# Linear attention on eight cores: scores over one head's 64 rows, and the states of two heads on the diagonal of one buffer

## Chip, cores and metric

One Trainium2 chip, all 8 of its cores. Every core runs the same program on its own share of the tokens. The metric is device time in microseconds, that of the slowest core, as the median of several executions.

## What is computed

The kernel is eight sublayers, each of the form x = x + layernorm(f(layernorm(x))), with f in turn: differential attention, a gated FFN, band attention, a shared-expert FFN, **linear attention**, an expert FFN, causal attention and a small local transformer of six layers. The change concerns the fifth alone:

```
qkv = (x @ w_qkv).reshape(b, t, 3, H, D)          # H = 16 heads of D = 64
q, k, v = qkv[:, :, 0], qkv[:, :, 1], qkv[:, :, 2]
gate = sigmoid((x @ w_gate).reshape(b, t, H, D))
q, k = elu(q) + 1, elu(k) + 1
k_cum = cumsum(k, axis=1)
kv = cumsum(k[..., None, :] * v[..., :, None], axis=1)
numerator = einsum('bthj,bthij->bthi', q, kv)
denominator = einsum('bthj,bthj->bth', q, k_cum)
out = numerator / (denominator[..., None] + 1e-6) * gate
return out.reshape(b, t, H * D) @ w_out
```

## The kernel before

A core holds 512 tokens (`TOK`) as four tiles of 128, and 128 model columns. Every sublayer is a block in which each engine runs its own list of instructions, ordered by semaphores; blocks follow one another through barriers. Before a sublayer, `norm` puts the turned, normalised input into `xnT` (128 model rows by 512 tokens). All data are f32; one f32 matmul is recorded as two MATMUL and two LDWEIGHTS instructions.

`linear_attention` goes over eight pairs of heads. A pair has 2 x 64 = 128 feature rows, head 0 on partitions 0-63, head 1 on 64-127. The cumulative sums are done by chunks of one tile: inside a tile through masked scores (`inner`), between tiles through a state of 64 x 65 for each head and tile (65 = `VW`, 64 values and a column of ones that yields the denominator). For a pair p, PE does:

- `project_turned`: K and Q for the next pair, turned, each one matmul of 512 columns (L749, L751). ACT makes exp(min(x, 0)) from them in two steps (L847, L849), DVE adds max(x, 0): keys into `kT` (L890), queries into `qz` (L898).
- `turn_keys`: three transposes of `kT` (L770), copied by ACT into `keys` (L855).
- `score`: for each tile, keys by queries for both heads at once (L780). `qz` has a half for each head with the other head's 64 rows at zero, so a contraction over all 128 rows gives the scores of one head. One matmul has 256 columns, 128 for each head. Two tiles go into each of two PSUM banks.
- `project` for V (L759), copied by ACT into `vals` (L861).
- `outer_products`: keys by values of both heads for three tiles, 130 columns (L790).
- `project` for the gates (L759), tanh on ACT (L868).
- `project_out` of the pair before the last (L823), accumulated over all pairs in one bank.
- `outputs`: for each tile and head, `inner` by `vals` (L802) and, except in the first tile, `qz` by `state` (L804), 65 columns each, accumulated on the same place of PSUM.
- `turn_outputs` of the pair before (L814), copied by ACT into `attT` (L874).

DVE does, in this order: `weigh` of the pair before (L930 to L937: denominator, gate, division), key features (L890), `mask` of the scores into `inner` (L906, two instructions), `add_states` (L917 and twice L920: the running sum of the outer products, both heads side by side, with a drain between two steps), query features (L898, two instructions of 64 partitions).

Scores wait until the pair before is weighed, as they use the same banks. Outputs wait for both masks and for the states. POOL is used at the start only: three memsets (L735, L737, L739) set the zero halves of `qz` and fill `vals` with ones, and PE waits for the semaphore `zeroed` before the first matmul of the block.

Two other places of the kernel are used for comparison. In `diff_attention`, L319 multiplies over 32 rows at a time, groups of rows in turn, into different banks; L339 is a full transpose and L331 multiplies probabilities by values. In the local transformer, L1584 multiplies over 64 rows, with 32 weight columns.

Of the kernel before, what the change touches and what calls it, by code (L numbers as in the profile page):

```python
# [20 lines left out]
ALU = mybir.AluOpType  # L21
# [3 lines left out]
P = 128  # L25
# [3 lines left out]
TOK = 512  # L29
TILES = TOK // P  # L30
# [656 lines left out]
def linear_attention(core, w):  # L687
# [8 lines left out]
    HEADS, HD = 16, 64  # L696
    PAIRS = HEADS // 2
    INNER = HEADS * HD
    VW = HD + 1
    K_BANK, Q_BANK, V_BANK, G_BANK, SCORES, TURN_BANK = 0, 1, 2, 3, 4, 7  # L700
    with ExitStack() as ctx:
        def sb(n, shape, dt=F32):
            return ctx.enter_context(nc.sbuf_tensor(f"la_{n}", shape, dt))

        relu = sb("relu", [P, 2, TOK])
        expo = sb("expo", [P, 2, TOK])
        kT = sb("kT", [P, 2, TOK])
        qz = sb("qz", [P, 2, 2, TOK])
        vals = sb("vals", [P, 2, TILES, 2, VW])
        gate = sb("gate", [P, 2, TILES, P])  # L710
        keys = sb("keys", [P, TILES - 1, P])
        inner = sb("inner", [P, TILES, 2, P])
        state = sb("state", [P, TILES, 2 * VW])
        rden = sb("rden", [P, 2, 2, 2])
        att = sb("att", [P, 2, TILES, 2, HD])
# [3 lines left out]
        S = namedtuple("Semaphores", names)(*[core.sem(f"la_{n}") for n in names])  # L719
        ps = core.ps  # L720
        block = ctx.enter_context(nc.Block())

        def exists(p):
            return 0 <= p < PAIRS

        def tile(t):
            return slice(t * P, (t + 1) * P)

        def outputs_ps(b):

            return ps[:, SCORES + b, 0:4 * VW].rearrange("p (t h c) -> p t h c", t=2, h=2)

        @block.gpsimd
        def _(pool):
            pool.memset(qz[0:HD, :, 1], 0.0)  # L735
            pool.drain()
            pool.memset(qz[HD:P, :, 0], 0.0)  # L737
            pool.drain()
            pool.memset(vals[:], 1.0).then_inc(S.zeroed, 1)  # L739

        @block.tensor
        def _(pe):
            def project_turned(p):

                if not exists(p):
                    return

                pe.wait_ge(S.k_ready, p)
                pe.matmul(ps[:, K_BANK, :], w.w_qkv[:, INNER + p * P:INNER + (p + 1) * P], core.xnT[:], start=True, stop=True).then_inc(S.k_psum, 1)  # L749
                pe.wait_ge(S.q_ready, p)  # L750
                pe.matmul(ps[:, Q_BANK, :], w.w_qkv[:, p * P:(p + 1) * P], core.xnT[:], start=True, stop=True).then_inc(S.q_psum, 1)  # L751

            def project(p, bank, weights, taken, done):

                if not exists(p):
                    return
                pe.wait_ge(taken, p)
                for t in range(TILES):
                    last = pe.matmul(ps[:, bank, tile(t)], core.xnT[:, tile(t)], weights[:, p * P:(p + 1) * P], start=True, stop=True)  # L759
                last.then_inc(done, 1)  # L760

            def turn_keys(p):
                if not exists(p):
                    return
                pe.wait_ge(S.k_ready, p + 1)

                if p >= 2:
                    pe.wait_ge(S.attT_ready, p - 1)
                for t in range(TILES - 1):
                    last = pe.transpose(ps[:, TURN_BANK, tile(t)], kT[:, p % 2, tile(t)], core.ident)  # L770
                last.then_inc(S.k_turned, 1)

            def score(p):
                if not exists(p):
                    return
                pe.wait_ge(S.q_ready, p + 1)

                pe.wait_ge(S.weighed, p)
                for t in range(TILES):
                    last = pe.matmul(ps[:, SCORES + t // 2, t % 2 * 2 * P:(t % 2 + 1) * 2 * P], kT[:, p % 2, tile(t)], qz[:, p % 2, :, tile(t)],  # L780
                                     start=True, stop=True)
                last.then_inc(S.scored, 1)

            def outer_products(p):
                if not exists(p):
                    return
                pe.wait_ge(S.keys_ready, p + 1)
                pe.wait_ge(S.v_ready, p + 1)
                for t in range(TILES - 1):
                    last = pe.matmul(ps[:, TURN_BANK, t * 2 * VW:(t + 1) * 2 * VW], keys[:, t], vals[:, p % 2, t].rearrange("p h c -> p (h c)"),  # L790
                                     start=True, stop=True)
                last.then_inc(S.outer_psum, 1)

            def outputs(p):
                if not exists(p):
                    return
                pe.wait_ge(S.masked, 2 * p + 2)
                pe.wait_ge(S.state_ready, p + 1)
                for t in range(TILES):
                    for h in range(2):  # L800
                        dst = outputs_ps(t // 2)[:, t % 2, h]
                        last = pe.matmul(dst, inner[:, t, h], vals[:, p % 2, t, h], start=True, stop=(t == 0))  # L802
                        if t:
                            last = pe.matmul(dst, qz[:, p % 2, h, tile(t)], state[:, t, h * VW:(h + 1) * VW], start=False, stop=True)  # L804
                last.then_inc(S.out_psum, 1)

            def turn_outputs(p):
                if not exists(p):
                    return
                pe.wait_ge(S.weighed, p + 1)  # L810

                pe.wait_ge(S.state_ready, min(p + 2, PAIRS))
                for t in range(TILES):
                    last = pe.transpose(ps[:, TURN_BANK, tile(t)], att[:, p % 2, t].rearrange("p h c -> p (h c)"), core.ident)  # L814
                last.then_inc(S.att_turned, 1)

            def project_out(p):
                if not exists(p):
                    return
                pe.wait_ge(S.attT_ready, p + 1)  # L820
                for t in range(TILES):

                    last = pe.matmul(core.y_ps[:, t], attT[:, tile(t)], w.w_out[:, p * P:(p + 1) * P], start=(p == 0 and t == 0), stop=(p == PAIRS - 1),  # L823
                                     skip_group_check=True)
                last.then_inc(S.y_psum, 1)

            pe.wait_ge(w.loaded, 16)
            pe.wait_ge(S.zeroed, 1)
            for p in range(-1, PAIRS + 2):
                project_turned(p + 1)  # L830
                turn_keys(p)
                score(p)
                project(p + 1, V_BANK, w.w_qkv[:, 2 * INNER:], S.v_ready, S.v_psum)
                outer_products(p)
                project(p + 1, G_BANK, w.w_gate, S.gate_ready, S.g_psum)
                project_out(p - 2)
                outputs(p)
                turn_outputs(p - 1)
# [46 lines left out]
        def _(dve):  # L885
# [6 lines left out]
            def query_features(p):  # L892
                if not exists(p):
                    return
                dve.wait_ge(S.q_exp, p + 1)
                for h in range(2):
                    half = slice(HD * h, HD * (h + 1))
                    last = dve.scalar_tensor_tensor(out=qz[half, p % 2, h], in0=ps[half, Q_BANK, :], scalar=0.0, in1=expo[half, 1], op0=ALU.max, op1=ALU.add)  # L898
                last.then_inc(S.q_ready, 1)

            def mask(p):
                if not exists(p):
                    return
                dve.wait_ge(S.scored, p + 1)
                for b in range(2):
                    dve.tensor_tensor(inner[:, 2 * b:2 * b + 2].rearrange("p t h q -> p (t h) q"), ps[:, SCORES + b, :].rearrange("p (a q) -> p a q", q=P),  # L906
                                      core.t.upper.unsqueeze(1).broadcast_to([P, 4, P]), ALU.mult).then_inc(S.masked, 1)

            def add_states(p):

                if not exists(p):
                    return
                dve.wait_ge(S.outer_psum, p + 1)
                for t in range(1, TILES):
                    src = ps[:, TURN_BANK, (t - 1) * 2 * VW:t * 2 * VW]
                    if t == 1:
                        last = dve.tensor_copy(state[:, t], src)  # L917
                    else:
                        dve.drain()
                        last = dve.tensor_tensor(state[:, t], state[:, t - 1], src, ALU.add)  # L920
                last.then_inc(S.state_ready, 1)

            def weigh(p):
# [1273 lines left out]
```

## Time and profile before

| | |
|---|---|
| median of 3 executions | 828.0 us (827.07 to 828.9) |
| profiled execution | 824.25 us |
| its span on the slowest core | 821.8 us (cores: 812.6 to 821.8) |
| PE busy | 657.2 us, 80% |
| DVE busy | 495.6 us, 60% |
| ACT busy | 375.6 us, 46% |
| POOL busy | 220.4 us, 27% |

All times of instructions are from the profiled execution, on core 3, in microseconds from the start of the span. The profiled execution's own time is 2.5 us over its span. Engines: PE is TensorE's matmul, PEld its weight load (which overlaps with PE), DVE is VectorE, ACT is ScalarE, POOL is GpSimd. PEclk is the granted clock of TensorE, where 1.00 is 2.4 GHz and 0.50 is 1.2 GHz.

### The profile page before, as it was taken

Reading aid. Unit: us, or ns where it says so; the run is one execution under the profiler, and the core shown is the slowest. Engines: PE = TensorE matmul, PEld = TensorE weight load, DVE = VectorE, ACT = ScalarE, POOL = GpSimd, SP = SyncE. Lnnn points to the kernel's source line nnn. Section 1 sums busy time; section 2 is a strip of 40 time slices with the busy share of each in tenths; the row PEclk is TensorE's granted clock in tenths of the full one; section 3 lists DMA queues with packets and bytes.
Section 4 is the critical chain, followed back from the end, with each engine's and each line's share of the span. In section 5 each row is a group of like instructions: output and inputs, shape, how many; then the busy total and the mean of one; then the engine's idle time right before and its main releaser. Section 6 shows DMA issues by size and latency. Waiting matters only on the chain. (4 is left out here: it accounts for less than half of the span.)

```text
span 821.2 us, 20549 instructions; the slowest of 8 cores (812.6 to 821.8 us)
## 1 busy us (share of the span) xinstructions
PE 657.2 (80%) x8490; PEld 450.9 (55%) x8490; DVE 495.6 (60%) x1096; ACT 375.6 (46%) x686; POOL 220.4 (27%) x189
## 2 busy tenths in 40 slices
PE   4965542999859959993569798899989899899873
PEld 2333331888845636661236566666656666666673
DVE  4453444555545456765457677777767777777832
ACT  4642322544223236552235355555555555555532
POOL 3001112000010032100345445325445444444400
PEclk8777775999979979997689899999999999999986
DMA  6960000000000000000001302303221230310100
GB/s 187 331 221 1 0 0 1 2 1 1 1 1 0 1 0 1 2 1 1 0 20 28 108 22 85 108 21 80 72 63 28 85 102 20 91 24 15 28 15 10
DMA packets 9307, 36.53 MB, mean 44 GB/s; under 512 B 2048, under 2 KB 2560, under 8 KB 7296
## 3 DMA queue, kind: packets, MB, share of 16 engines
q1 hardware_dynamic: 9216, 35.24, 14.6%
q8 instruction: 67, 1.10, 0.6%
q14 instruction: 24, 0.20, 0.1%
HBM read 26.38 MB, written 0.20 MB: 32 GB/s over the span
## 5 line engine op out<-in xcount | busy, mean ns | idle before, releaser
L1474 POOL TENSOR_TENSOR lt_qb<-lt_qa,lt_qb 128x1024 f32<-128x1024 f32 x36 | 84.9, 2358 | 182.3 <-DVE lt_qb L1839 182.3
L1530 PE MATMUL ps<-w_layer,lt_xT 128*128 128x512 f32 x144 | 79.5, 661 | 5.2 <-ACT lt_xT L1708 4.3
L140 POOL TENSOR_SCALAR x<-x,shift 128x128 f32<-128x128 f32 x24 | 14.1, 603 | 257.1 <-DVE mv L89 257.1
L1479 POOL TENSOR_TENSOR lt_rot<-lt_qb,lt_rr 128x1024 f32<-128x1024 f32 x36 | 68.4, 1901 | 34.3 <-ACT lt_rr L228 30.7
L1819 DVE TENSOR_REDUCE lt_ss<-lt_sq 128x16 f32<-128x1024 f32 x36 | 43.7, 1215 | 37.9 <-ACT lt_sq L1715 37.9
L1715 ACT ACTIVATE lt_sq<-ps 128x1024 f32<-128x1024 f32 x36 | 36.9, 1025 | 61.7 <-PE ps L1530 61.7
L1540 PE MATMUL ps<-tables,lt_rot 128*128 128x128 f32 x288 | 41.1, 288 | 16.8 <-POOL lt_rot L1479 16.8
L1540 PEld LDWEIGHTS ps<-tables,lt_rot 128*128 128x128 f32 x288 | 34.4, 149 | 32.4 <-POOL lt_rot L1479 29.9
L148 PE MATMUL ps<-tables,xn 128*128 128x128 f32 x28 | 9.0, 465 | 53.0 <-DVE xn L132 53.0
L1839 DVE TENSOR_TENSOR lt_qb<-ps,lt_rope 128x512 f32<-128x512 f32 x72 | 46.0, 681 | 0.0
L1174 PE MATMUL ps<-ca_kT,ca_qz 128*128 128x384 f32 (+3 forms) x128 | 44.1, 448 | 0.9 <-POOL ca_qz L1163 0.9
L1836 DVE TENSOR_TENSOR lt_qa<-ps,lt_rope 128x1024 f32<-128x1024 f32 x36 | 43.9, 1220 | 0.0
L1246 ACT ACTIVATE ca_pr<-ps,ca_top 128x512 f32<-128x512 f32 (+3 forms) x64 | 31.2, 527 | 25.4 <-DVE ca_top L1271 24.8
L1552 PE MATMUL ps<-w_layer,lt_xT 128*64 128x512 f32 x144 | 41.3, 656 | 1.8 <-DVE lt_qT L1387 1.8
L1271 DVE TENSOR_REDUCE ca_top<-ps 128x1 f32<-128x512 f32 (+3 forms) x64 | 29.1, 486 | 21.5 <-PE ps L1177 20.7
L1584 PE MATMUL ps<-lt_kT,lt_qT 64*32 64x64 f32 (+1 forms) x2688 | 35.2, 217 | 8.5 <-issue 7.7
L1633 PE MATMUL ps<-w_layer,lt_attT 128*128 128x128 f32 x288 | 36.8, 281 | 5.4 <-ACT lt_attT L1760 5.4
L1633 PEld LDWEIGHTS ps<-w_layer,lt_attT 128*128 128x128 f32 x288 | 33.6, 192 | 9.4 <-ACT lt_attT L1760 9.4
L1584 PEld LDWEIGHTS ps<-lt_kT,lt_qT 64*32 64x32 f32 x2688 | 29.0, 106 | 17.8 <-issue 16.6
L1530 PEld LDWEIGHTS ps<-w_layer,lt_xT 128*128 128x128 f32 x144 | 25.8, 209 | 22.2 <-issue 14.5
L148 PEld LDWEIGHTS ps<-tables,xn 128*128 128x128 f32 x28 | 5.1, 182 | 56.4 <-DVE xn L132 48.2
L1610 PE MATMUL ps<-lt_vals,lt_prT 64*32 64x64 f32 x2304 | 32.0, 225 | 4.0 <-issue 4.0
(279 smaller groups left out, 1544.6 us busy)
## 6 DMA issues: line engine op xcount, KB each, us to landing
w_layer<-in_layers SPq DMA_DIRECT2D x6, 1600.0 KB, 9.0
w_layer<-in_layers SPq DMA_DIRECT2D x6, 1152.0 KB, 6.9
lt_vals<-lt_vals SPq DMA_DIRECT2D x36, 128.0 KB
lt_vals<-lt_vals SPq DMA_DIRECT2D x60, 64.0 KB
w_sublayer<-in_weights SPq DMA_DIRECT2D x1, 3076.0 KB, 27.4
w_sublayer<-in_weights SPq DMA_DIRECT2D x1, 2560.0 KB, 19.7
tables<-in_tables SPq DMA_DIRECT2D x1, 1681.0 KB, 11.6
w_sublayer<-in_weights SPq DMA_DIRECT2D x1, 576.0 KB, 5.3
```

The source lines that it names most:

```text
L1174: pe.matmul(ps[:, c, col:col + (t + 1) * P], qz[:, 2 * (pair % 2) + h, t * P:(t + 1) * P], kT[:, 0:(t + 1) * P], start=True, stop=False, s ...
L1474: pool.tensor_tensor(qb[:, c], qa[:, c], qb[:, c], ALU.add)
L1479: pool.tensor_tensor(rot[:, c].rearrange(heads, c=HD), qb[:, c].rearrange(heads, c=HD), rr[:, c].unsqueeze(2).broadcast_to([P, HEADS, HD]) ...
L1530: last = pe.matmul(ps[:, a, :], turned_input(n), weights(n).qkv[:, a * BANK:(a + 1) * BANK], start=True, stop=True)
L1540: last = pe.transpose(ps[:, 2 * c + p // 4, (p % 4) * P:(p % 4 + 1) * P], rot[:, c, p * P:(p + 1) * P], core.ident[:])
L1552: last = pe.matmul(ps[64 * odd:64 * odd + 64, pair, :], turned_input(n)[:, KEYS * pair:KEYS * (pair + 1)], weights(n).qkv[:, 2 * INNER + o ...
L1584: last = pe.matmul(ps[own:own + WIN, 4 + odd, p * KEYS + at:p * KEYS + at + keys.stop - keys.start], qT[h, n % 2, p, own:own + WIN], kT[h, ...
L1633: last = pe.matmul(ps[:, 6, 0:D], attT[:, p], weights(n).wo[:, p, :], start=(p == 0), stop=(p == PAIRS - 1))
L1715: act.activation(sq[:, c], ps[:, 2 * c:2 * c + 2, :].rearrange(flat), ACT.Square).then_inc((S.q_squared, S.k_squared)[c], 1)
L1819: dve.tensor_reduce(ss[:, c], sq[:, c].rearrange(heads, c=HD), AX_X, ALU.add)
L1836: dve.tensor_tensor(qa[:, c].rearrange(heads, c=HD), src, r[:, 2 * c, t].unsqueeze(1).broadcast_to([P, HEADS, HD]), ALU.mult)
L1839: last = dve.tensor_tensor(qb[:, c].rearrange(heads, c=HD)[:, :, a], src[:, :, o], r[:, 2 * c + 1, t, a].unsqueeze(1).broadcast_to([P, HEA ...
```

## The change

The zero-padded queries `qz` give way to plain turned queries `qT`. Scores are made for each head by its own 64 rows: two matmuls of 128 columns for each tile in place of one of 256, head h into bank `SCORES + h`. `inner` has its heads outermost to match, and each of the two mask instructions handles one head.

The states of a pair lie on the diagonal of `state`: head 0 on rows 0-63 and columns 0-64, head 1 on rows 64-127 and columns 65-129; the rest is zero. One matmul of 130 columns over all 128 rows therefore gives the state's part of both heads' outputs. It is issued first, and the two products with `inner` are accumulated on top. `add_states` adds each head's part by an instruction of its own, 64 x 65. The query features are one instruction. POOL sets the off-diagonal parts of `state` to zero (two memsets of 64 x 260) and only the ones columns of `vals` to one (16 elements on each partition).

```diff
-        qz = sb("qz", [P, 2, 2, TOK])
+        qT = sb("qT", [P, 2, TOK])
...
-        inner = sb("inner", [P, TILES, 2, P])
+        inner = sb("inner", [P, 2, TILES, P])
...
+        def own(h):
+            return slice(HD * h, HD * (h + 1))
...
-            pool.memset(qz[0:HD, :, 1], 0.0)
-            pool.drain()
-            pool.memset(qz[HD:P, :, 0], 0.0)
-            pool.drain()
-            pool.memset(vals[:], 1.0).then_inc(S.zeroed, 1)
+            for h in range(2):
+
+                pool.memset(state[own(h), :, (1 - h) * VW:(2 - h) * VW], 0.0)
+                pool.drain()
+            pool.memset(vals[:, :, :, :, HD:VW], 1.0).then_inc(S.zeroed, 1)
...
                 for t in range(TILES):
-                    last = pe.matmul(ps[:, SCORES + t // 2, t % 2 * 2 * P:(t % 2 + 1) * 2 * P], kT[:, p % 2, tile(t)], qz[:, p % 2, :, tile(t)],
-                                     start=True, stop=True)
+                    for h in range(2):
+                        last = pe.matmul(ps[:, SCORES + h, tile(t)], kT[own(h), p % 2, tile(t)], qT[own(h), p % 2, tile(t)], start=True, stop=True)
...
                 for t in range(TILES):
+                    if t:
+                        pe.matmul(outputs_ps(t // 2)[:, t % 2].rearrange("p h c -> p (h c)"), qT[:, p % 2, tile(t)], state[:, t, :],
+                                  start=True, stop=False, skip_group_check=True)
                     for h in range(2):
-                        dst = outputs_ps(t // 2)[:, t % 2, h]
-                        last = pe.matmul(dst, inner[:, t, h], vals[:, p % 2, t, h], start=True, stop=(t == 0))
-                        if t:
-                            last = pe.matmul(dst, qz[:, p % 2, h, tile(t)], state[:, t, h * VW:(h + 1) * VW], start=False, stop=True)
+                        last = pe.matmul(outputs_ps(t // 2)[:, t % 2, h], inner[:, h, t], vals[:, p % 2, t, h],
+                                         start=(t == 0 and h == 0), stop=True, skip_group_check=True)
...
-                for h in range(2):
-                    half = slice(HD * h, HD * (h + 1))
-                    last = dve.scalar_tensor_tensor(out=qz[half, p % 2, h], in0=ps[half, Q_BANK, :], scalar=0.0, in1=expo[half, 1], op0=ALU.max, op1=ALU.add)
-                last.then_inc(S.q_ready, 1)
+                dve.scalar_tensor_tensor(out=qT[:, p % 2], in0=ps[:, Q_BANK, :], scalar=0.0, in1=expo[:, 1], op0=ALU.max, op1=ALU.add).then_inc(S.q_ready, 1)
...
-                for b in range(2):
-                    dve.tensor_tensor(inner[:, 2 * b:2 * b + 2].rearrange("p t h q -> p (t h) q"), ps[:, SCORES + b, :].rearrange("p (a q) -> p a q", q=P),
+                for h in range(2):
+                    dve.tensor_tensor(inner[:, h], ps[:, SCORES + h, :].rearrange("p (a q) -> p a q", q=P),
                                       core.t.upper.unsqueeze(1).broadcast_to([P, 4, P]), ALU.mult).then_inc(S.masked, 1)
...
                 for t in range(1, TILES):
-                    src = ps[:, TURN_BANK, (t - 1) * 2 * VW:t * 2 * VW]
-                    if t == 1:
-                        last = dve.tensor_copy(state[:, t], src)
-                    else:
+                    if t > 1:
                         dve.drain()
-                        last = dve.tensor_tensor(state[:, t], state[:, t - 1], src, ALU.add)
+                    for h in range(2):
+                        rows, cols = own(h), slice(h * VW, (h + 1) * VW)
+                        src = ps[rows, TURN_BANK, (t - 1) * 2 * VW + h * VW:(t - 1) * 2 * VW + (h + 1) * VW]
+                        if t == 1:
+                            last = dve.tensor_copy(state[rows, t, cols], src)
+                        else:
+                            last = dve.tensor_tensor(state[rows, t, cols], state[rows, t - 1, cols], src, ALU.add)
                 last.then_inc(S.state_ready, 1)
```

## Rows read from the trace of the kernel before

**Rows 1.** Spans and granted TensorE clock of the cores: the slowest one

```profile
core 3: 821.8 us, clock 0.904
```

**Rows 2.** Busy time of each engine in stretches: first and last of five

```profile
165.00:175.00 10.00, 10.00 (x74) 8.79 (x73) 6.02 (x14) 4.50 (x8) 0.00 (x0) 1.00 0.00 0
...
205.00:215.00 10.00, 10.00 (x74) 8.79 (x73) 5.38 (x14) 3.94 (x8) 0.00 (x0) 1.00 0.00 0
```

**Rows 3.** Timeline of PE, one middle pair: start, duration, engine, line, operands

```profile
183.73 0.78 PE L802 MATMUL ps<-la_vals,la_inner 128*128 128x65 f32 x6
...
186.81 0.61 PE L814 MATMUL ps<-tables,la_att 128*128 128x128 f32 x4
...
187.25 1.02 PE L749 MATMUL ps<-xnT,w_sublayer 128*128 128x512 f32 x2
...
188.11 1.02 PE L751 MATMUL ps<-xnT,w_sublayer 128*128 128x512 f32 x2
...
189.30 1.89 PE L780 MATMUL ps<-la_qz,la_kT 128*128 128x256 f32 x8
...
191.03 1.05 PE L759 MATMUL ps<-w_sublayer,xnT 128*128 128x128 f32 x8
```

**Rows 4.** Timeline from 180 to 189 us: masks, outer products, states, weighing

```profile
180.59 1.29 DVE L906 TENSOR_TENSOR la_inner<-ps,tables 128x512 f32<-128x512 f32 x2 [0.89 <-PE ps L780]
...
181.28 0.84 PE L790 MATMUL ps<-la_vals,la_keys 128*128 128x130 f32 x6
...
181.95 1.05 PE L759 MATMUL ps<-w_sublayer,xnT 128*128 128x128 f32 x8
182.15 0.29 DVE L917 COPY la_state<-ps 128x130 f32<-128x130 f32 x1 [0.28 <-PE ps L790]
182.52 0.66 DVE L920 TENSOR_TENSOR la_state<-la_state,ps 128x130 f32<-128x130 f32 x2
...
183.62 0.75 PEld L802 LDWEIGHTS ps<-la_vals,la_inner 128*128 128x128 f32 x6
...
188.35 0.69 DVE L937 TENSOR_TENSOR la_att<-la_att,la_rden 128x512 f32<-128x512 f32 x1
```

**Rows 5.** Other stages: timelines of PE and PEld, a group, a stretch

```profile
40.93 0.95 PE L319 MATMUL ps<-da_qz,da_kT 32*128 32x256 f32 x16
41.81 0.85 PE L331 MATMUL ps<-da_probs,da_vals 128*32 128x384 f32 x8
42.59 0.66 PE L339 MATMUL ps<-tables,da_outT 128*128 128x128 f32 x4
43.18 1.14 PE L319 MATMUL ps<-da_qz,da_kT 32*128 32x512 f32 x8
44.25 0.86 PE L331 MATMUL ps<-da_probs,da_vals 128*32 128x256 f32 x16
...
40.93 0.76 PEld L319 LDWEIGHTS ps<-da_qz,da_kT 32*128 32x128 f32 x16 [0.84 <-issue]
...
L1584 PE MATMUL ps<-lt_kT,lt_qT 64*32 64x64 f32 x1728 | 34.5, 227 | 6.5 <-issue 6.5
...
41.00:42.00 1.00, 1.00 (x20) 0.84 (x24) 0.29 (x1) 0.10 (x1) 0.00 (x0) 1.00 1.00 341
```

**Rows 6.** Timeline: POOL's memsets and the first projection

```profile
0.77 0.10 POOL L2060 MEMSET rms_eps<- 128x1 f32 x1
...
135.61 0.94 POOL L735 MEMSET la_qz<- 64x1024 f32 x1 [0.71 <-POOLq L119]
...
138.81 2.04 PE L749 MATMUL ps<-xnT,w_sublayer 128*128 128x512 f32 x2 [3.86 <-POOL la_vals L739]
```

**Rows 7.** Who waited for whom, 137 to 237 us: total, times, longest

```profile
PE ps L802 <- DVE la_state L920: 1.5, 3, 0.8
```

**Rows 8.** Busy time and clock in stretches: core 3, then core 4

```profile
144.00:145.00 1.00, 1.00 (x7) 1.00 (x6) 0.99 (x2) 0.68 (x2) 0.00 (x0) 0.51 0.00 0
...
140.00:141.00 1.00, 1.00 (x4) 0.41 (x3) 0.00 (x0) 0.93 (x2) 0.00 (x0) 0.77 0.00 0
```

## Prediction, made before the changed kernel was run

> **What bounds the kernel now.** I read the clocks of the cores first: core 3 ends last, at 821.8 us with a granted clock of 0.904 [rows 1], and no core is far from it, so I read core 3. The change touches one sublayer, linear attention, so I looked for its stage and asked which engine is full there. It begins at 135.6 us with the first memset [rows 6]. In the middle of it, in each stretch of 10 us from 165 to 215, PE is busy for all of it, DVE for 5.4 to 6.0 us and ACT for 3.9 to 4.5, POOL for none, at full granted clock [rows 2]. The end of the stage is therefore set by how much PE has to do for each of eight head pairs. The last pair is different: nothing is left to fill PE with, and PE waits for DVE's states [rows 7].
>
> The timeline of one pair in the middle gives the terms [rows 3]: outputs from 183.73 to 186.81 (3.08 us, 28 instructions, an f32 matmul being two), turned outputs 0.44, K and Q projection 1.72 (two of 188.11 - 187.25), turned keys 0.33 (the rest up to 189.30), scores from 189.30 to 191.03 (1.73 us, 8 instructions), V projection 0.89. With the outer products (6 instructions at 0.11, from 181.28 to 181.95 [rows 4]), the gates and the output projection (0.89 each, as V) that is 10.6 us a pair.
>
> **Outputs.** The 28 instructions start 3.08/28 = 0.110 us apart, though each streams 65 columns. The outer products stream 130 columns and start (181.95 - 181.28)/6 = 0.112 apart [rows 4]. So width up to 130 is free here, and number counts. The change replaces the six state products of 65 columns by three of 130: 28 instructions become 22, 6 x 0.11 = **0.66 us a pair, 5.3 us over eight**. Their other ordering (state first, the two inner ones on top) adds no instruction. Bounds: nothing reads slower than L790's 0.112 at this width, so the term lies within 0.6 and 0.7 a pair, unless accumulating on top of another instruction's 130 columns stalls. Both kinds of product already accumulate onto one another in before, at the same pace, so I price that at nothing.
>
> **Scores.** Before: 8 instructions of 128 rows and 256 columns in 1.73 us, 0.216 each [rows 3]. After: 16 of 64 rows and 128 columns. Width says 0.108 each, 1.73 in a row: no gain at all, if they run one after another. They alternate between rows 0-63 and rows 64-127, in two banks. Whether two such halves run at once, this stage of the trace does not show, but differential attention does, with quarters [rows 5]: eight instructions L319 of 32 rows and 512 columns start at 43.18 and the next kind at 44.25, so 1.07 us. One such instruction of 512 columns at full height takes 188.11 - 187.25 = 0.86 for two, 0.43 each [rows 3], so eight in a row would be 3.4 us. Two on each of four row groups are 0.86, and 0.21 is left. Sixteen of them, half 256 and half 128 wide, take 41.81 - 40.93 = 0.88; in a row they would be 8 x 0.216 + 8 x 0.11 = 2.6, and in four groups 0.65, with 0.23 left. So groups overlap fully, and leaving the mode costs about 0.22. Entering it: four full transposes L339 take 43.18 - 42.59 = 0.59 where four cost 0.44, so 0.15. For the new scores: two groups with 8 instructions of 0.108 each are 0.86, plus 0.22 and 0.15, 1.23. Saved: 1.73 - 1.23 = **0.50 us a pair, 4.0 over eight**. Bounds: 0.87 a pair if entering and leaving cost nothing (7.0), and a loss of 16 x 0.11 + 0.37 - 1.73 = 0.40 a pair if nothing overlaps (-3.2). I take 0.50, since the row it comes from is the same kind of work in the same kernel. In the local transformer, 1728 instructions of 64 rows and 64 columns keep PE busy for 34.5 us, 20 ns each [rows 5]: the half-height groups overlap as well, though there the columns are split too.
>
> The number of weight loads in the scores doubles. In differential attention 16 loads of 32 rows and 128 columns are over in 0.76 us, 48 ns apart [rows 5]. The Trainium skill ("TensorE: Matmul & The Clock Gate", LDWEIGHTS) says that a load's time goes by its columns and not by its rows, about 107 ns for 128 columns; by that alone, 16 loads would fill 1.7 us and the score term would be nothing or a loss. The same page (Part 3, The mechanism) lets loads of different row groups overlap, and the trace agrees with this second rule. "TensorEngine Tiling (Array Packing)" (Key Properties) says that a switch of the tiling mode drains TensorE; the 0.15 and 0.22 above agree.
>
> **Memsets.** PE has to wait for `zeroed`: the first of three memsets begins with the block at 135.61, and the first projection starts at 138.81, after 3.86 us of waiting for POOL [rows 6]. PE could not start before the block, so at about 135.6. POOL's price goes with elements: 0.94 for 1024, 0.10 for one [rows 6]. For the new 4 x 65 = 260 that is 0.10 + 0.84 x 260/1024 = 0.31, and about 0.11 for 16 ones. The three old ones fill 138.81 - 135.61 = 3.20 with 3 x 0.95 of work, so 0.12 goes to each drain or hand-over. Ready at 135.61 + 2 x 0.43 + 0.11 + 0.1 = 136.7: **2.1 us**. Bounds: 3.2 if POOL were free, 1.0 if the strided memsets over the state cost a full 0.95. How long PE then works at the low clock (1.2 GHz) varies: core 3 starts at 138.81 and still has 0.51 in 144:145, core 4 has 0.77 in 140:141 already [rows 8]. An earlier start moves this within such bounds; that is plus or minus 2 us on one core, zero on average.
>
> **VectorE.** The query features become one instruction of 128 partitions in place of two of 64 (one instruction of 512 columns saved, 0.69 us by L937 [rows 4]), hidden in both kernels behind the outputs on PE. The states become six instructions of 64x65 for three of 128x130. An instruction of 512 columns takes 0.69 (L937), one of 130 takes 0.29 (L917) [rows 4]: 1.05 ns a column, so 65 columns give 0.22. The second of two without a drain between them may start some 0.08 before the first ends (two masks L906 take 1.29 for 2 x 0.69). So 3 x 0.36 + 2 x 0.08 = 1.24 against 182.52 + 0.66 - 182.15 = 1.03: +0.2. At worst six at 0.291: 1.9, +0.87. What waits: the outputs on PE. In the middle, states are ready at 183.18, and PE comes to the outputs at 183.62, so 0.44 covers the 0.2. The output projection is that cover; without it (pairs 0 and 1) and in the last pair PE waits for L920 already, 1.5 us in three waits [rows 7]. There the 0.2 shows in full: **-0.6 us**. Worst case: -0.9 for those three and 0.43 on each of the other five, -4.8.
>
> Two other waits have little cover. Scores wait for the weighing of the pair before, which ends at 188.35 + 0.69 = 189.04 [rows 4], and the first score product is at 189.30 [rows 3]. Neither end moves: between outputs and scores PE does the same work. The outer products wait for the keys that ACT copies while PE is at the scores; PE gets there 0.5 us earlier, still after scores and V projection, some 2.1 us. ACT and DVE have slack of four microseconds a pair and more [rows 2], and lose about one.
>
> **Sum.** 5.3 + 4.0 + 2.1 - 0.6 = 10.8 us. The profiled execution took 824.25 (span 821.8, so 2.5 lies around it), the median of the runs is 828.0, 0.45% above it. The stages behind follow one another through barriers, so the gain is kept to the end: 824.25 becomes about 813.4, and the median 828.0 - 10.8 = **817.2 us**. About 0.2% (1.7 us) is what a measurement can tell from nothing.
>
> **Rivals.**
> First, the two halves do not overlap. For: in this stage nothing is split by rows; the loads double. Against: [rows 5]. Then the scores lose 3.2 in place of gaining 4.0: 10.8 - 7.2 = 3.6, **824.4 us**. Chance 0.10. The rule of the Trainium skill on load time ("TensorE: Matmul & The Clock Gate", LDWEIGHTS) would give the same when read alone.
> Second, the states become the bound. Six short instructions at 0.29, after the drains, end behind the output projection: -4.8 for -0.6, so 6.6 us, **821.4**. For: the cover is only 0.44. Against: short instructions are cheaper than long ones in the rows. Chance 0.12.
> Third, on the other side: the clock. With half-height work and more gaps, TensorE would fall to its low level (1.2 GHz) inside the stage. Work that takes x us at the high clock takes 2x at the low one, so the gain of 10.8 is used up once 10.8 us of work (a bit more than one pair) run low; three pairs, 28 us of work, would give 828.0 - 10.8 + 28 = **845 us**. For: the low clock does occur right ahead, with PE idle [rows 8]. Against: in differential attention, where the quarter-height work is done, the clock is 1.00 in 41:42, with PE full [rows 5]. Chance 0.03.
> Fourth, the memsets alone work out and the outputs are stalled by the accumulation, so that 22 products take what 28 took: 10.8 - 5.3, **822.5**. Chance 0.05.
> My forecast: 0.70, with its own range of 814 to 820, from the costs of mode switches (+3, -2), memsets (1 either way) and the clock's rise.
>
> The range of all: 813.8 to 822.6, which leaves out the serial scores and the clock, and ends at the low side where switches are free and the start is lucky. Faster 0.94, same 0.03 (a serial score with a bad start), slower 0.03.
>
> **What the new profile would show.** Outputs: 22 PE instructions, about 2.4 us from first to next kind. Scores: 16, with 1.2 us to the first V product; 1.7 or more would be the first rival. First projection at 136.7, not 138.8. States on DVE some 1.24 us in all, and no wait of PE for them in the middle pairs; such waits in all eight would be the second. PE busy all the time from the third pair to the seventh, with a period of 10.6 - 1.16 = 9.5 us, at clock 1.00; anything less is the third. I am wrong if the period shrinks by less than 0.7.

## The result, and the profile after

Over 19 executions of each, side by side, the kernel before takes 828.77 us in the median and the changed one 819.11: 9.7 us less, with a ratio of 0.9881 and a 95% interval of 0.9864 to 0.9898. Forecast were 817.2 us, 10.8 less; of the 1.9 us between 817.2 and 819.11, 0.8 is the kernel before, which took 828.0 when the forecast was made. In some executions (most of experiment 1, where cores 0 and 1 of the profile show a clock of 0.81) one die runs at a lower granted clock whatever the kernel is: ratios and intervals leave these out, medians do not, and so the length of the stage carries the argument.

The two profiled executions differ by 3.9 us only (824.25 and 820.33), where the forecast had 10.8 (down to 813.4). The rest of the kernel makes that difference: outside the stage, the slowest core takes 724.3 us before (core 3, mean clock 0.904) and 731.1 in the changed kernel (core 4, 0.899), while core 2 of the same execution is done after 804.3 us, at 0.913. One profiled execution cannot show the gain in the total; the stage can.

The stage can be read to a tenth of a microsecond: from the start of the first memset to the start of the last output projection. One line of before (core 3) and one of the changed kernel (core 4, its slowest) give the end; the columns are the shortest, median and longest duration in ns, and the first and last start in us.

```profile
L823 PE MATMUL ps<-w_sublayer,la_attT x64: 273/275/377, 172.2 to 233.1; 128*128 128x128 f32 x64
```

```profile
L827 PE MATMUL ps<-w_sublayer,la_attT x64: 273/275/377, 167.9 to 223.4; 128*128 128x128 f32 x64
```

With the first memset at 135.61 [rows 6] and at 136.02 (below), the stage was 97.5 us long and is 87.4. The median over the eight cores goes from 97.5 to 87.5. So 10.0 us are gained in the stage, and the total shows 9.7, with an interval of 8.5 to 11.3: within that, nothing is given back behind it. The cores of one execution differ by more than a tenth, 96.7 to 97.9 before and 87.4 to 88.0 now, mostly by when the granted clock rises in the first pair.

The start of the stage in the changed kernel, timeline of POOL and PE:

```profile
136.02 0.74 POOL L740 MEMSET la_state<- 64x260 f32 x2 [0.71 <-POOLq L119]
136.88 0.13 POOL L742 MEMSET la_vals<- 128x16 f32 x1
137.11 2.05 PE L752 MATMUL ps<-xnT,w_sublayer 128*128 128x512 f32 x2 [1.75 <-POOL la_vals L742]
```

The first projection follows the first memset by 1.09 us, where it was 3.20 [rows 6].

One middle pair of it on core 4, in order of time:

```profile
181.51 1.02 PE L752 MATMUL ps<-xnT,w_sublayer 128*128 128x512 f32 x2
...
183.23 0.49 PE L773 MATMUL ps<-tables,la_kT 128*128 128x128 f32 x3
...
183.65 1.16 PE L784 MATMUL ps<-la_qT,la_kT 64*128 64x128 f32 x16
...
184.74 1.16 PE L762 MATMUL ps<-w_sublayer,xnT 128*128 128x128 f32 x8
184.86 1.29 DVE L907 TENSOR_TENSOR la_inner<-ps,tables 128x512 f32<-128x512 f32 x2 [0.27 <-PE ps L784]
185.74 0.84 PE L793 MATMUL ps<-la_vals,la_keys 128*128 128x130 f32 x6
...
186.61 0.46 DVE L922 COPY la_state<-ps 64x65 f32<-64x65 f32 x2 [0.46 <-PE ps L793]
187.15 0.98 DVE L924 TENSOR_TENSOR la_state<-la_state,ps 64x65 f32<-64x65 f32 x4
187.30 1.06 PE L827 MATMUL ps<-w_sublayer,la_attT 128*128 128x128 f32 x8
...
188.28 0.63 PE L807 MATMUL ps<-la_vals,la_inner 128*128 128x65 f32 x4
188.74 0.44 PE L804 MATMUL ps<-la_state,la_qT 128*128 128x130 f32 x2
...
190.75 0.60 PE L818 MATMUL ps<-tables,la_att 128*128 128x128 f32 x4
...
191.19 1.02 PE L752 MATMUL ps<-xnT,w_sublayer 128*128 128x512 f32 x2
```

Scores go from 183.65 to 184.74: 1.09 us for 16 instructions, where 8 took 1.73 [rows 3]. Around them some of it is lost: three turned keys and the switch take 0.42 (183.23 to 183.65; 0.33 before), and the first V projection behind them 1.00 (184.74 to 185.74; 0.89 before). Net, 1.73 - 1.09 - 0.09 - 0.11 = 0.44 us a pair. Outputs take 190.75 - 188.28 = 2.47 us, 0.112 for each of 22 (3.08 for 28 before); without the wait described next they take 2.40 (experiment 4). Adding the states takes 187.15 + 0.98 - 186.61 = 1.52 us, where it was 1.03 [rows 4], and they are complete at 188.13; the outputs start at 188.28, 0.98 after the output projection began, where eight such products need 0.89. So PE waits a little under 0.1 us for states in the middle as well. The next K projection comes 191.19 - 181.51 = 9.68 us after the last one (10.64 before, so 0.96 less).

PE is still the full engine there, at full clock, in the two stretches that hold this pair:

```profile
175.00:185.00 10.00, 10.00 (x85) 8.57 (x82) 5.92 (x17) 4.74 (x10) 0.00 (x0) 1.00 0.00 0
185.00:195.00 10.00, 10.00 (x84) 8.63 (x84) 6.10 (x17) 4.81 (x9) 0.00 (x0) 1.00 0.01 2
```

And the list of waits shows what grew, for 137 to 233 us (total, times, longest):

```profile
PE ps L807 <- DVE la_state L924: 2.8, 3, 1.1
```

It was 1.5 us in three waits [rows 7]. The first of the three waits, in pair 0:

```profile
147.98 1.05 PE L762 MATMUL ps<-w_sublayer,xnT 128*128 128x128 f32 x8
149.84 0.63 PE L807 MATMUL ps<-la_vals,la_inner 128*128 128x65 f32 x4 [0.81 <-DVE la_state L924]
```

A wait costs more than the idle time given with it. Eight such products of L762 take 0.89 us when the next kind follows at once, so the outputs are late by 149.84 - 147.98 - 0.89 = 0.97 us for an idle time of 0.81.

### The profile page after: what moved, and what is told of

It reads as the page before. It is cut to its first block and busy times, and to the rows that moved or that the text cites. A ratio compares the mean times of both kernels' runs of the same rounds, so it can differ in the third digit from the quotient of the medians.

```text
span 818.5 us, 20579 instructions; the slowest of 8 cores (804.3 to 818.5 us)
## 1 busy us (share of the span) xinstructions
PE 650.3 (79%) x8488; PEld 443.4 (54%) x8506; DVE 493.7 (60%) x1112; ACT 375.1 (46%) x686; POOL 218.4 (27%) x189
## 5 line engine op out<-in xcount | busy, mean ns | idle before, releaser
L1534 PE MATMUL ps<-w_layer,lt_xT 128*128 128x512 f32 x144 | 82.2, 681 | 4.3 <-ACT lt_xT L1712 4.3
L1544 PEld LDWEIGHTS ps<-tables,lt_rot 128*128 128x128 f32 x288 | 36.2, 154 | 31.6 <-POOL lt_rot L1483 27.0
L1637 PE MATMUL ps<-w_layer,lt_attT 128*128 128x128 f32 x288 | 39.0, 291 | 5.4 <-ACT lt_attT L1764 5.4
L1637 PEld LDWEIGHTS ps<-w_layer,lt_attT 128*128 128x128 f32 x288 | 35.7, 202 | 9.5 <-ACT lt_attT L1764 9.5
L226 ACT ACTIVATE lt_sd<-lt_sd 128x1 f32<-128x1 f32 x18 | 3.6, 203 | 69.6 <-DVE lt_sd L1897 69.6
```

Source lines behind the costliest of these rows:

```text
L1534: last = pe.matmul(ps[:, a, :], turned_input(n), weights(n).qkv[:, a * BANK:(a + 1) * BANK], start=True, stop=True)
L1544: last = pe.transpose(ps[:, 2 * c + p // 4, (p % 4) * P:(p % 4 + 1) * P], rot[:, c, p * P:(p + 1) * P], core.ident[:])
L1637: last = pe.matmul(ps[:, 6, 0:D], attT[:, p], weights(n).wo[:, p, :], start=(p == 0), stop=(p == PAIRS - 1))
```

## Experiments

Twelve runs were made, in three sets of four: nine new kernels, and three of the kernels once more. "Period" is the distance between two K projections in the middle of the stage; "stage" the median over the cores of one profiled execution.

| kernel | period, us | stage, us |
|---|---|---|
| before | 10.64 | 97.5 |
| changed | 9.68 | 87.5 |
| split scores alone, in the kernel before | 10.20 | 93.4 |
| full-height scores | 10.18 | 91.95 |
| one head after the other | 10.23 | 91.75 |
| whole states | 9.53 | 85.5 |
| state products by head | 10.36 | 94.4 |
| states last | 9.58 | 83.6 |
| memsets waited for later | 9.68 | 87.0 |
| states last and memsets later | as states last | 83.15 |
| memsets later, in the kernel before | 10.64 | 94.3 |

**1. The split scores alone**

```diff
-                    last = pe.matmul(ps[:, SCORES + t // 2, ...], kT[:, p % 2, tile(t)], qz[:, p % 2, :, tile(t)], ...)
+                    for h in range(2):
+                        own = slice(HD * h, HD * (h + 1))
+                        last = pe.matmul(ps[:, SCORES + h, tile(t)], kT[own, p % 2, tile(t)], qz[own, p % 2, h, tile(t)], start=True, stop=True)
```

> The kernel before, with the scores alone changed: each head over its own 64 rows, 16 instructions in two banks, head by head. Queries stay zero-padded, states, outputs and memsets stay as before. Theory (the halves run side by side): the scores fall from 1.73 to about 1.1 us a pair, of which some 0.2 goes for entering and leaving the mode, so 0.44 a pair: 3.5 us in all, 0.996 of the time before. Rival (the whole gain is that of outputs and memsets; 16 loads in a row cost what 8 wide products cost): no gain or a loss of up to 3 us, 1.000 to 1.004.

The stage is 93.4 us long, 4.1 less than before (and the same without cores 0 and 1). Core 3:

```profile
187.24 0.49 PE L770 MATMUL ps<-tables,la_kT 128*128 128x128 f32 x3
...
187.66 1.16 PE L782 MATMUL ps<-la_qz,la_kT 64*128 64x128 f32 x16
...
188.75 1.16 PE L759 MATMUL ps<-w_sublayer,xnT 128*128 128x128 f32 x8
```

The scores are 1.09 us as in the changed kernel, the period falls by 0.44. Eight times that is 3.5, and the stage gains 4.1: behind the last K projection it is 1.3 us shorter, for the scores of two pairs, and the reason for the 0.4 over twice 0.44 was not looked for. The theory holds; the rival, no gain from scores, is out. The median of the totals, 840.92 us, and that of the kernel before beside it, 853.36, cannot resolve 4 us: the verdict is the stage's.

**2. Full-height scores**

```diff
-                        last = pe.matmul(ps[:, SCORES + h, tile(t)], kT[own(h), p % 2, tile(t)], qT[own(h), p % 2, tile(t)], start=True, stop=True)
+                        last = pe.matmul(ps[:, SCORES + h, tile(t)], kT[:, p % 2, tile(t)], qT[:, p % 2, tile(t)], start=True, stop=True)
```

> The changed kernel with its 16 score instructions of 128 columns, but each over all 128 rows in place of 64. The scores then hold the sum over both heads, so this part of the computation is not the reference's. Theory (the gain is overlap of two row groups): 16 instructions follow one another at 0.108 us, 1.73 us where the changed kernel has 1.09, less the two switches (0.2): about 0.45 to 0.55 us more a pair, 3.5 to 4.4 us over the changed kernel, ratio to before about 0.993. Rival (the gain comes from instructions of 128 columns or from the banks, not from the rows): as the changed kernel, 0.988.

```profile
184.59 0.49 PE L773 MATMUL ps<-tables,la_kT 128*128 128x128 f32 x3
...
184.91 1.95 PE L784 MATMUL ps<-la_qT,la_kT 128*128 128x128 f32 x16
...
186.70 1.06 PE L762 MATMUL ps<-w_sublayer,xnT 128*128 128x128 f32 x8
```

The same 16 instructions, same columns, same banks, take 1.79 us; the stage grows by 4.45 us to 91.95, the period by 0.50. The total was 825.78 us. The gain of the scores thus comes from the two row groups working side by side, and the changing of banks alone gives nothing. (The scores hold the sum over both heads here, so this part of the result is not the reference's.) One sees the switch too: turned keys to scores takes 0.32 here and 0.42 with halves.

**3. One head after the other**

```diff
-                for t in range(TILES):
-                    for h in range(2):
+                for h in range(2):
+                    for t in range(TILES):
```

> The changed kernel with the order of the score products turned: all four tiles of head 0, then all four of head 1, where it alternates. Theory A (each row group has its own queue and runs ahead, as the eight instructions of 512 columns in differential attention did in 1.07 us): the two heads still overlap, scores stay at 1.1 to 1.3 us, the total within 1.5 us of the changed kernel. Theory B (instructions start in program order, so a second group only overlaps with its neighbour in the order): nearly nothing overlaps, scores take about 1.75 to 2.0 us, 0.7 to 0.9 a pair more, 5.5 to 7 us over the changed kernel, ratio to before 0.995 to 0.997.

```profile
185.96 1.71 PE L784 MATMUL ps<-la_qT,la_kT 64*128 64x128 f32 x16
...
187.60 1.16 PE L762 MATMUL ps<-w_sublayer,xnT 128*128 128x128 f32 x8
```

1.64 us, and a stage of 91.75: 4.25 over the changed kernel; the total was 827.15. Theory A (the groups run ahead of one another over eight instructions) falls. B is nearly right: only neighbours in the order overlap; its size of 5.5 to 7 us was too high by 1.3 or more, as a string of half-height instructions of one group starts every 0.096 us ((1.71 - 0.27)/15, with 0.27 the duration of one) in place of 0.11. In the alternating order it is (1.16 - 0.27)/15 = 0.059, where two groups fully side by side would give half of 0.096, 0.048. The gain needs the alternation that the change has.

**4. Whole states**

```diff
-                    for h in range(2):
-                        rows, cols = own(h), slice(h * VW, (h + 1) * VW)
...
+                    src = ps[:, TURN_BANK, (t - 1) * 2 * VW:t * 2 * VW]
+                    if t == 1:
+                        last = dve.tensor_copy(state[:, t], src)
+                    else:
+                        last = dve.tensor_tensor(state[:, t], state[:, t - 1], src, ALU.add)
```

> The changed kernel with the states added as before, three instructions of 128x130 in place of six of 64x65. The off-diagonal blocks of the state are then not zero, so the outputs contain the other head's state: this part is not the reference's. Theory (the split states are late: 1.52 us in place of 1.03, waits of PE of 0.09 us in the middle pairs and 0.49 in pairs 0, 1 and 7): 1.9 us faster than the changed kernel, PE's wait for states back from 2.8 to 1.5 us. Rival (PE is full anyway, states cost nothing): no difference.

```profile
PE ps L807 <- DVE la_state L922: 1.3, 3, 0.6
```

The stage is 85.5, 2.0 us less; the waits fall by 1.5 us, and the period by 0.15. The total was 818.44 us. The split states cost 2.0 us, where my sum had 0.6. (The blocks off the diagonal are not zero here, so this part of the result is not the reference's.) A middle pair of core 4:

```profile
185.57 1.06 PE L827 MATMUL ps<-w_sublayer,la_attT 128*128 128x128 f32 x8
186.46 0.56 PE L807 MATMUL ps<-la_vals,la_inner 128*128 128x65 f32 x4
...
188.86 0.61 PE L818 MATMUL ps<-tables,la_att 128*128 128x128 f32 x4
```

The outputs start 0.89 us after the output projection, so without a wait, and take 188.86 - 186.46 = 2.40 us, 0.109 for each of 22. The small wait of the changed kernel in its middle pairs thus costs 0.09 ahead of the outputs and another 0.07 in them. Five pairs at 0.15 and 1.5 us in the three long waits are 2.2, where the stage shows 2.0.

**5. State products by head**

```diff
-                        pe.matmul(outputs_ps(t // 2)[:, t % 2].rearrange("p h c -> p (h c)"), qT[:, p % 2, tile(t)], state[:, t, :], ...)
+                        for h in range(2):
+                            pe.matmul(outputs_ps(t // 2)[:, t % 2, h], qT[:, p % 2, tile(t)], state[:, t, h * VW:(h + 1) * VW],
+                                      start=(h == 0), stop=False, skip_group_check=True)
```

> The changed kernel with the state products by head again: two of 65 columns over all 128 rows for each tile in place of one of 130, on the same diagonal state, so outputs are 28 instructions again. Scores, states on DVE, memsets stay changed. Theory (PE counts instructions of 0.11 us here, width up to 130 is free): 6 instructions more a pair, 0.6 to 0.67 us, 4.8 to 5.3 over eight pairs, the stage from 87.5 to 92.3 - 92.8 us. Rival (narrower products are cheaper, the gain of the outputs is smaller than 4 us and the rest comes from elsewhere): less than 91.5 us.

The period grows by 0.68 us to 10.36, six instructions of 0.112: 5.4 us over eight pairs, as the theory has it. But the stage is 94.4 and not 92.3 to 92.8, another 1.5 us longer. The outputs of pair 0 on core 2, and its stretches (columns as in [rows 2]), show where:

```profile
148.53 0.63 PE L808 MATMUL ps<-la_vals,la_inner 128*128 128x65 f32 x4 [0.81 <-DVE la_state L925]
...
148.00:150.00 2.00, 1.47 (x13) 1.50 (x14) 1.07 (x3) 0.36 (x1) 0.00 (x0) 1.00 0.01 4
150.00:152.00 2.00, 2.00 (x16) 2.00 (x15) 0.00 (x0) 0.00 (x0) 0.00 (x0) 0.74 0.00 0
152.00:154.00 2.00, 2.00 (x5) 1.11 (x5) 1.28 (x6) 0.00 (x0) 0.00 (x0) 0.50 0.00 0
154.00:158.00 4.00, 4.00 (x34) 3.04 (x33) 2.45 (x4) 2.97 (x6) 0.00 (x0) 0.95 0.01 2
```

PE had waited 0.81 us for the states of pair 0, and about 2.4 us after the wait, with PE busy all the time, the granted clock fell to its low level (1.2 GHz) for about 3.4 us, which costs at most half of that, 1.7. 5.4 + 1.7 = 7.1, measured 6.9. Seven of the eight cores show this fall. Core 3 does not, and its stage is 93.3: 5.8 over the changed kernel's 87.5, of which 0.4 lies between the first and the second K projection. So the six instructions cost 5.4 us where the clock holds. In the changed kernel, with the same wait, no such fall shows, nor on core 3 here, whose wait is 0.81 us too: the wait alone does not decide it, and what does was not tested. The total, four executions of 826.61 to 872.68 us, decides nothing.

**6. States last**

```diff
-                pe.wait_ge(S.state_ready, p + 1)
                 for t in range(TILES):
-                    if t:
-                        pe.matmul(... qT[:, p % 2, tile(t)], state[:, t, :], start=True, stop=False, ...)
                     for h in range(2):
-                        last = pe.matmul(... inner[:, h, t], ..., start=(t == 0 and h == 0), stop=True, ...)
+                        pe.matmul(... inner[:, h, t], ..., start=(t % 2 == 0 and h == 0), stop=(t == 0), ...)
+                pe.wait_ge(S.state_ready, p + 1)
+                for t in range(1, TILES):
+                    last = pe.matmul(... qT[:, p % 2, tile(t)], state[:, t, :], start=False, stop=True, ...)
```

> The changed kernel with the order inside the outputs turned: all eight products with the masked scores first, then the wait for the states, then the three state products on top. Theory (PE waits for states, 2.8 us in pairs 0, 1 and 7 and 0.09 in each of the others): 16 instructions, 1.8 us of work, cover the late states, the waits go, stage 87.5 to about 84.3 us. Rival (the wait only moves: masks or the weighing are then late instead): stage above 86.5 us, and another wait of PE in the place of the old one.

Core 5:

```profile
175.88 0.46 DVE L922 COPY la_state<-ps 64x65 f32<-64x65 f32 x2 [0.46 <-PE ps L793]
176.41 0.98 DVE L924 TENSOR_TENSOR la_state<-la_state,ps 64x65 f32<-64x65 f32 x4
176.57 1.06 PE L827 MATMUL ps<-w_sublayer,la_attT 128*128 128x128 f32 x8
...
177.46 1.90 PE L803 MATMUL ps<-la_vals,la_inner 128*128 128x65 f32 x16
179.19 0.89 PE L807 MATMUL ps<-la_state,la_qT 128*128 128x130 f32 x6
```

The outputs start 0.89 us after the output projection, so without a wait, and no wait of PE for states is left in the list of waits. The stage is 83.6, 3.9 us less, with the theory at 3.2: 2.8 of waits and 0.1 in each other pair. The theory had taken idle time for cost: with 0.16 more for each of the three long waits, as read in pair 0 above, and five pairs at 0.10 it is 3.8. The total was 815.68 us, a ratio of 0.9838 (0.9789 to 0.9888) to the kernel before.

**7. Memsets waited for later**

```diff
-            pe.wait_ge(S.zeroed, 1)
             for p in range(-1, PAIRS + 2):
                 project_turned(p + 1)
                 turn_keys(p)
                 score(p)
+                if p < 0:
+                    pe.wait_ge(S.zeroed, 1)
                 project(p + 1, V_BANK, w.w_qkv[:, 2 * INNER:], S.v_ready, S.v_psum)
```

> The changed kernel with PE's wait for the memsets put behind the first K and Q projections, ahead of the first V projection. Theory (the start is a plain wait for POOL of 1.75 us before the first projection, of which 1.0 lies inside the block): first projection 0.1 us after the first memset starts in place of 1.1, stage 87.5 to 86.5 us. Rival (the low clock at the start gives it back: TensorE rises at the same moment as before, and the microsecond gained is one at half speed): 87.0 us.

The first projection starts 0.2 us after the first memset (1.1 in the changed kernel), but the stage is 87.0, only 0.5 shorter, which is the rival's figure. From the first projection to the second K projection it takes 6.4 us on every core; in the changed kernel that was 6.0 on five cores and 6.4 to 6.6 on three. By the clocks of stretches of 1 us, the granted clock rises 5.9 to 6.1 us after the first memset on every core here, and on five cores of the changed kernel (6.8 to 7.2 on the other three). So PE starts 0.9 us earlier and the clock does not: about half of the earlier start is spent at the low level. The total was 820.01 us, with a ratio of 0.9912 (0.9882 to 0.9943), which does not tell it from the changed kernel.

**8. States last and memsets waited for later**

> Both edits, states last and memsets waited for later. Theory: the two gains add up, stage about 83.3 us, 4.2 us under the changed kernel, ratio to the kernel before about 0.983. Rival: one of them hides the other, stage 84.3 us or more.

The stage is 83.15, the gains add up there; 813.88 us, ratio 0.9838 (0.9798 to 0.9878).

**9. The memsets alone, in the kernel before.** The edit is that of experiment 7.

> The kernel before, with one edit: PE waits for the three old memsets (2.9 us of POOL) behind the first K and Q projections, ahead of the first V projection, and not ahead of everything. Theory (the 2.1 us that the smaller memsets gave are a wait at the start, of 3.2 us in the kernel before): first projection 0.2 us after the first memset starts, up to 3.0 us earlier, part of which goes back at the low clock, as the same edit in the changed kernel took 0.9 from the start and 0.5 from the stage. Stage from 97.5 to between 94.5 and 96 us. Rival (V's projection and what follows wait in its place): above 97 us.

The stage goes from 97.5 to 94.3 us, 3.2 less and a little more than expected, for a first projection that comes 3.0 us earlier (0.2 in place of 3.2 after the first memset). The changed kernel, whose first projection still waits until 1.1, has 2.1 of it. The total was 825.31 us, ratio 0.9974 (0.9952 to 0.9996).

**10 to 12. The changed kernel and both versions once more, on one chip with experiment 9**

> The changed kernel once more, beside the two versions with states last on the same chip. Stage 87.5 us, ratio to before 0.988.

> States last, once more, with five rounds: stage 83.6 us as before, so 3.9 us under the changed kernel, ratio to before 0.983.

> States last and memsets waited for later, once more: stage 83.2 us, 4.3 us under the changed kernel, ratio to before 0.983. Whether the 0.4 us of the memsets show beside states last alone is within the noise.

| | stage, us | median, us | ratio to before (95%) |
|---|---|---|---|
| changed | 87.4 | 820.15 | 0.9926 (0.9897 to 0.9954) |
| states last | 83.7 | 813.76 | 0.9851 (0.9828 to 0.9875) |
| states last, memsets later | 83.15 | 815.63 | 0.9873 (0.9844 to 0.9901) |

The kernel before was at 825.97 here. The stages repeat to 0.1 us. The ratio of the changed kernel came out higher than in the 19 runs (0.9881) and than expected, with a stage of the same length; the cause lies outside the stage and was not looked for. States last beats both kernels, its interval lies below that of the changed one. The 0.5 us of the memsets does not show beside it.

## Why the prediction came out as it did

| term, us | forecast | measured | by |
|---|---|---|---|
| outputs, 28 to 22 instructions | 5.3 | 5.4 | 3.08 - 2.40 = 0.68 a pair (experiment 4), 0.68 (experiment 5) |
| scores | 4.0 | 3.5 to 4.45 | 0.44 a pair in the middle; stage 4.1 (experiment 1), 4.45 (experiment 2) |
| memsets | 2.1 | 2.1 | start of the stage; experiment 9 |
| states on DVE | -0.6 | -2.0 | experiment 4 |
| sum | 10.8 | 9.6, taking 5.4, 4.1, 2.1 and -2.0; stage 10.0, total 9.7 | |

The period says the same: it was to shrink by 1.16 us and shrank by 0.96, which is 0.68 + 0.44 - 0.15. The 0.4 us between 9.6 and the stage's 10.0 is no more than the clock moves at the start: from the first to the second K projection took 5.0 to 6.6 us over the cores before (6.6 on core 3) and 6.0 to 6.6 now (6.0 on core 4). That bit is luck.

**Bound.** PE set the stage before and after. That the outputs go by the number of instructions and not by their width was right: 22 at 0.109 us without a wait.

**Scores.** Their row was quarter-height work of another stage, and it carried over: the overlap is there, and switches cost 0.2 us. Its split was off in two places that nearly cancel. Scores with the exit were to take 1.08 (1.09 measured) and the entry 0.15 (0.09), but the first projection behind needs another 0.11; so 0.44 a pair and not 0.50. What I read from the row was too strong in one respect: I took groups to overlap fully, whatever the order. They do so nearly (0.059 us an instruction against 0.048), and experiment 3 shows that they need the alternation. Why the eight wide instructions of differential attention were done in 1.07 us, in pairs of the same group, stays open.

**States.** This is the step that was mis-sized: "65 columns give 0.22" held (a mean of 0.221 us), but "the second of two without a drain between them may start some 0.08 before the first ends" did not. Two copies take 0.46, twice 0.22 and more. The 0.08 came from two masks of 128 partitions. The trace of before had a nearer row, two instructions on one half of the partitions each, which last 1.38 us together with a median of 0.688 for one (L898, core 3), so with no overlap:

```profile
183.09 1.38 DVE L898 SCALAR_TENSOR_TENSOR la_qz<-ps,la_expo 64x512 f32<-64x512 f32 x2
```

Why halves do not overlap and the two masks do, no experiment tests. So the states take 1.52 us and not 1.24, 0.49 more than before and not 0.2; and that is a bit more than the cover of 0.44 that I had read. The prediction had a price for this in its second rival, whose mechanism set in (waits in the middle pairs too, which the forecast's signs had excluded), at 0.15 us each and not 0.43. I had counted 0.2 on each of the three uncovered pairs; it is over 0.4 there, (2.8 - 1.5)/3.

**Memsets.** 0.31 us for 64x260, as forecast, and 0.13 for the ones (0.11); the start at 1.09 against a forecast of 136.7 - 135.6 = 1.1.

**Rivals.** Serial halves: out (experiments 1 and 2). The clock: it did not fall in the changed kernel's stage; experiment 5 shows that it can, for 1.7 us at most, far from the 10.8 needed. Stalled accumulation: out, as 22 instructions take 2.47 us and not the 3.08 of 28, and run at 0.109 to 0.112 each.

The Trainium skill ("TensorE: Matmul & The Clock Gate", LDWEIGHTS) has it that load time goes by columns. The trace agrees: the single load of 64 rows lasts about as long as that of 128 (medians of 188 and 192 ns in experiments 3 and 2, more than the 107 ns that the prediction took from this rule). And yet 16 of them are over in 0.97 us in the alternating order, in 1.52 as two strings and in 1.86 at full height. The rule on overlap between row groups of the same page of the Trainium skill (Part 3, The mechanism) agrees with these three.

## What to carry to other kernels

Where an engine is full with short products, count instructions: joining two narrow products into one of 130 columns saved 0.11 us each here, at the price of an operand that must be exactly zero off the diagonal, and whose upkeep falls to another engine. Before moving work to that engine, read how much cover its last result has, and if it has little, reorder the consumer: all products that do not need it first (3.9 us here). Half-height products gained here only in alternation between the halves: as two strings, 1.64 us and 0.2 for the switches are more than the 1.73 of the wide ones.

## What the runs showed of the hardware

- Sixteen f32 score instructions of 128 columns take 1.79 us at full height, 1.64 as two strings of half height, and 1.09 when the halves alternate.
- Entering and leaving half-height work costs about 0.09 and 0.11 us.
- f32 products of 65 and 130 columns both start every 0.109 to 0.112 us.
- Two DVE instructions of 64x65 on different halves of the partitions, with no drain between them, take 0.46 us, no less than one after the other (0.22 each); two of 64x512 take 1.38 (0.69 each). Two masks of 128x512 take 1.29 (0.69 each).
- PE, idle for 0.81 us, was late by 0.97, and in the middle pairs a wait of 0.09 us cost 0.15.
- TensorE's clock can dip to its low level for some 3.4 us in a stage in which PE is nearly full: on seven cores in experiment 5, between the first and the second pair. No other kernel here had it at that place; in the kernel before, cores 4 and 7 had one in the last pair.
